# Moving the second layer norm's statistics of layer 1 out of the attention loop and into the normalisation phase, by chunks

**Profile.** The page is one execution under the profiler, slowest core; times in us unless marked ns, Lnnn a source line. Parts: engine busy times, 40 slices in busy tenths (PEclk is TensorE's granted clock), DMA queues, the critical chain, the costliest instruction groups (busy, mean ns, idle before and its releaser), DMA issues. The chain is left out here.

```text
span 1229.9 us, 40087 instructions
## 1 busy us (share of the span) xinstructions
PE 1005.9 (82%) x16123; PEld 804.0 (65%) x16123; DVE 802.4 (65%) x1636; ACT 780.4 (63%) x1706; POOL 779.9 (63%) x807
## 2 busy tenths in 40 slices
PE   6789999999999964698776387799976599999970
PEld 4467777777777763698666243565644579988870
DVE  6678888887887858410000277699977747676775
ACT  5355555555655633687556475577764689988983
POOL 6667687688677530477777410788860178888864
PEclk9789999999999987799999699799997789999995
DMA  4733232222321025211112500200009411111117
GB/s 131 157 71 55 51 58 54 54 53 53 60 52 26 8 54 171 77 53 51 51 53 52 158 1 1 73 7 6 6 4 241 122 46 45 44 47 47 42 34 211
DMA packets 120840, 79.32 MB, mean 64 GB/s; under 512 B 44144, under 2 KB 111120, under 8 KB 120528
## 3 DMA queue, kind: packets, MB, share of 16 engines
q1 hardware_dynamic: 111568, 58.12, 20.8%
q0 software_dynamic: 9088, 18.63, 5.1%
HBM read 58.15 MB, written 17.76 MB: 62 GB/s over the span
## 5 line engine op out<-in xcount | busy, mean ns | idle before, releaser
L2075 ACT ACTIVATE act_x_m<-ps_h_x_m,fc_bias_x_m 128x256 f32<-128x256 f32 (+1 forms) x480 | 185.2, 470 | 66.5 <-PE ps_h_x_m L2014 60.5
L2014 PE MATMUL ps_h_x_m<-x_T_x_m,fc_x_m 128*128 128x256 f32 (+1 forms) x960 | 205.2, 365 | 4.4 <-ACT x_T_x_m L2083 2.3
L967 ACT ACTIVATE probT<-ps_t 128x512 f32<-128x512 f32 (+1 forms) x208 | 118.6, 594 | 140.8 <-PE ps_t L795 139.6
L2186 POOL DMA_INDIRECT x_rows_x_m<-h_dram,token_m x142 | 140.2, 987 | 96.5 <-POOLq L1709 57.0
L2014 PEld LDWEIGHTS ps_h_x_m<-x_T_x_m,fc_x_m 128*128 128x128 f32 x960 | 166.7, 196 | 23.9 <-issue 6.3
L2196 POOL DMA_INDIRECT y_dram<-y_x_m,dest_m x142 | 142.0, 1000 | 48.0 <-issue 40.6
L2033 PE MATMUL ps_o_x_m<-proj_x_m,act_x_m 128*128 128x128 f32 x1136 | 144.5, 279 | 33.0 <-DVE y_x_m L2121 25.4
L2033 PEld LDWEIGHTS ps_o_x_m<-proj_x_m,act_x_m 128*128 128x128 f32 x1136 | 133.8, 193 | 42.2 <-ACT act_x_m L2075 26.7
L717 POOL TENSOR_TENSOR rel_y<-rel_raw,own_rows 128x1024 f32<-128x1024 f32 x64 | 130.6, 2045 | 22.6 <-ACT rel_raw L975 22.6
L897 DVE TENSOR_REDUCE neg_max<-ps_s 128x8 f32<-128x512 f32 (+1 forms) x64 | 95.4, 1491 | 67.8 <-PE ps_s L780 67.7
L2121 DVE TENSOR_TENSOR y_x_m<-ps_o_x_m,out_rows_m 128x256 f32<-128x256 f32 (+1 forms) x40 | 15.8, 394 | 164.2 <-DMA y_dram<-y_x_m,dest_m 120.9
(11 more groups left out here) (309 smaller groups left out, 2118.6 us busy)
## 6 DMA issues: line engine op xcount, KB each, us to landing
q_spread<-q_dram SPq DMA_DIRECT2D x256, 64.0 KB
got_m<-y_dram SPq DMA_DIRECT2D x32, 256.0 KB, 5.0
h_dram<-h_rows_m SPq DMA_DIRECT2D x16, 256.0 KB, 2.4
x_rows_x_m<-h_dram,token_m POOLq DMA_INDIRECT x142, 2.6
y_dram<-y_x_m,dest_m POOLq DMA_INDIRECT x142, 2.3
x<-L_attn_x SPq DMA_DIRECT2D x8, 256.0 KB, 3.8
q_dram<-qT SPq DMA_DIRECT2D x8, 256.0 KB, 12.0
gates<-gate_dram SPq DMA_DIRECT2D x16, 128.0 KB, 4.3
```

What stands on the lines that cost most here:

```text
L967: act.activation(probT[to:to + n, store(m, ch), :, (2 * j + s) % 4, :], ps_t[row:row + n, t % 2, :].rearrange("p (g c) -> p g c", g=GROUPS ...
L2014: m = pe.matmul(ps_h[:, l, g, f % 2, 0:w], fc[:, slot, l, f * P:(f + 1) * P], x_T[:, slot % 2, 0:w], start=True, stop=True)
L2075: m = act.activation(out[:, slot % 2, f, 0:w], ps_h[:, l, g, f % 2, 0:w], ACT.Tanh if l else ACT.Gelu, scale=0.5 if l else 1.0, bias=fc_bi ...
L2186: pool.indirect_dma_start(out=x_rows[:, slot, h, :], out_offset=None, in_=k.h_dram, in_offset=bass.IndirectOffsetOnAxis(ap=r.token[:, c:c ...
```

**Starting point.**

- time, median of 3 runs: 1231.63 us (1230.49 to 1233.41)
- profiled execution: 1231.63 us, span 1229.9 us
- busy over the span: PE 82%, DVE 65%, ACT 63%, POOL 63%
- second attention, 800 to 910 us: PE 102.6, DVE 102.3, ACT 81.2, POOL 90.3 us busy of 110; granted clock 1.00
- normalisation of layer 1, 921 to 941 us: PE 14.7, DVE 12.2, ACT 12.4 us busy of 20; granted clock 0.83
- four tiles normalised: VectorE 1.10 us (layer 1 here), ScalarE 1.65 us (another phase)
- square root, reciprocal of 4 columns: 0.29 us, 0.17 us
- modulation of a chunk, each copy of rows: 1.02 us, 0.40 to 0.44 us

**Task.**

```python
def _layernorm(x, axis=-1, eps=1e-05):
    m = jnp.mean(x, axis=axis, keepdims=True)
    v = jnp.var(x, axis=axis, keepdims=True)
    return (x - m) / jnp.sqrt(v + eps)
...
    h = _layernorm(x, axis=-1) * (1 + ca) + sa
    x = x + ga * _L1_attn_ref(h, L1_attn_wq, L1_attn_bq, L1_attn_wk, L1_attn_bk, L1_attn_wv, L1_attn_bv, L1_attn_wo, L1_attn_bo, L1_attn_wi1, L1_attn_bi1, L1_attn_wi2, L1_attn_bi2)
    h = _layernorm(x, axis=-1) * (1 + cb) + sb
    x = x + gb * _L1_ffn_ref(h, L1_ffn_Wr, L1_ffn_br, L1_ffn_Wi, L1_ffn_bi, L1_ffn_Wg, L1_ffn_bg, L1_ffn_Wo, L1_ffn_bo, L1_ffn_gamma, L1_ffn_beta)
```

**Change tried.** The statistics leave the loop of the second attention. `norm_phase` gets a flag `counted`, true for layer 0 only, where the order of the work stays what it was. For layer 1 each chunk's statistics are computed in the phase itself, one chunk ahead; square root and reciprocal are taken for 4 columns at a time; and the odd chunks are normalised by ScalarE (scale and bias, with a shift that VectorE computes), the even ones by VectorE. The statistics read the same x as before.

```diff
--- before.py
+++ after.py
@@ -74,7 +74,7 @@
         self.eng.wait_ge(self.sem, self.n)
 
 
-def norm_phase(nc, k, name, layer, beside, r):
+def norm_phase(nc, k, name, layer, beside, r, counted):
 
     with ExitStack() as ctx:
         def sb(n, s, dt=F32):
@@ -83,24 +83,38 @@
         def sem(n):
             return phase_semaphore(nc, k, n + name)
 
-        std, rstd = sb("std", [P, NT]), sb("rstd", [P, NT])
+        stats = sb("stats", [P, 4, 6])
+        std, rstd, shift = sb("std", [P, NT]), sb("rstd", [P, NT]), sb("shift", [P, NT])
         normed = sb("normed", [P, 3, CH])
         ident_w = sb("ident_w", [P, C + E])
         ps_out = ctx.enter_context(nc.psum_tensor("ps_out" + name, [P, 2, CH], F32))
         ps_rows = ctx.enter_context(nc.psum_tensor("ps_rows" + name, [P, 3, CH], F32))
-        std_ready = sem("std_ready")
-        rstd_ready, normalised = sem("rstd_ready"), sem("normalised")
+        stats_ready, var_ready, std_ready = sem("stats_ready"), sem("var_ready"), sem("std_ready")
+        rstd_ready, shift_ready, norm_dve, norm_act = sem("rstd_ready"), sem("shift_ready"), sem("norm_dve"), sem("norm_act")
         back, h_ready, rows_turned, ident_copied = sem("back"), sem("h_ready"), sem("rows_turned"), sem("ident_copied")
         block = ctx.enter_context(nc.Block())
         beside(block)
+        LAG = 0 if counted else 1
+
         def chunk(c):
 
             return 0 <= c < NCH
+
+        def by_act(c):
+
+            return not counted and c % 2 == 1
+
+        def wait_normed(eng, c):
+
+            if by_act(c):
+                eng.wait_ge(norm_act, c // 2 + 1)
+            else:
+                eng.wait_ge(norm_dve, c + 1 if counted else c // 2 + 1)
 
         @block.tensor
         def _(pe):
             def turn_back(c):
-                pe.wait_ge(normalised, c + 1)
+                wait_normed(pe, c)
                 wait(pe, h_ready, c - 1)
                 for j in range(4):
                     m = pe.transpose(ps_out[:, c % 2, j * P:(j + 1) * P], normed[:, c % 3, j * P:(j + 1) * P], k.ident[:, :])
@@ -125,35 +139,75 @@
 
         @block.vector
         def _(dve):
+            def statistics(n):
+                wait(dve, var_ready, n)
+                dve.nop(nofuse=True)
+                for j in range(4):
+                    m = dve.bn_stats(stats[:, j, :], k.x[:, 4 * n + j, :])
+                m.then_inc(stats_ready, 1)
+                dve.wait_ge(stats_ready, n + 1)
+                dve.nop(nofuse=True)
+                for j in range(4):
+                    m = dve.bn_aggr(k.moments[:, 4 * n + j, :], stats[:, j, :])
+                m.then_inc(var_ready, 1)
+
+            def invert(i, cols):
+                dve.wait_ge(std_ready, i + 1)
+                dve.reciprocal(rstd[:, cols], std[:, cols]).then_inc(rstd_ready, 1)
+                dve.wait_ge(rstd_ready, i + 1)
+
             def normalise(c):
+                if by_act(c):
+                    cols = slice(4 * c, 4 * c + 4)
+                    dve.scalar_tensor_tensor(out=shift[:, cols], in0=k.moments[:, cols, 0], scalar=-1.0,
+                                             in1=rstd[:, cols], op0=ALU.mult, op1=ALU.mult).then_inc(shift_ready, 1)
+                    return
                 wait(dve, back, c - 2)
                 dve.nop(nofuse=True)
                 for j in range(4):
                     t = 4 * c + j
                     m = dve.tensor_scalar(normed[:, c % 3, j * P:(j + 1) * P], k.x[:, t, :],
                                           k.moments[:, t, 0:1], rstd[:, t:t + 1], ALU.subtract, ALU.mult)
-                m.then_inc(normalised, 1)
+                m.then_inc(norm_dve, 1)
 
             def copy_rows(c):
                 dve.wait_ge(rows_turned, 2 * c + 2)
                 dve.tensor_copy(r.rows[:, 4 * c + 2:4 * c + 4, :],
                                 ps_rows[:, (2 * c + 1) % 3, 0:2 * (C + E)].rearrange("p (j c) -> p j c", j=2)).then_inc(r.rows_dve, 1)
 
-            dve.wait_ge(std_ready, 1)
-            dve.reciprocal(rstd[:, :], std[:, :]).then_inc(rstd_ready, 1)
-            dve.wait_ge(rstd_ready, 1)
-            for n in range(NCH + 2):
+            if counted:
+                invert(0, slice(0, NT))
+            for n in range(NCH + LAG + 2):
                 if n == 2:
                     dve.tensor_copy(ident_w[:, 0:C], k.ident[:, :]).then_inc(ident_copied, 1)
                     dve.wait_ge(r.w_in, r.loads)
                     dve.tensor_copy(ident_w[:, C:C + E], r.w[:, :]).then_inc(ident_copied, 1)
-                if chunk(n):
-                    normalise(n)
-                if chunk(n - 2):
-                    copy_rows(n - 2)
+                if not counted and chunk(n):
+                    statistics(n)
+                c = n - LAG
+                if chunk(c):
+                    if not counted:
+                        invert(c, slice(4 * c, 4 * c + 4))
+                    normalise(c)
+                if chunk(c - 2):
+                    copy_rows(c - 2)
 
         @block.scalar
         def _(act):
+            def deviations(i, cols):
+                if not counted:
+                    act.wait_ge(var_ready, i + 1)
+                act.activation(std[:, cols], k.moments[:, cols, 1], ACT.Sqrt, bias=k.eps[:, 0:1]).then_inc(std_ready, 1)
+
+            def normalise(c):
+                act.wait_ge(shift_ready, c // 2 + 1)
+                wait(act, back, c - 2)
+                for j in range(4):
+                    t = 4 * c + j
+                    m = act.activation(normed[:, c % 3, j * P:(j + 1) * P], k.x[:, t, :], ACT.Identity,
+                                       scale=rstd[:, t:t + 1], bias=shift[:, t:t + 1])
+                m.then_inc(norm_act, 1)
+
             def modulate(c):
                 act.wait_ge(back, c + 1)
                 for s in range(CH // T):
@@ -167,12 +221,18 @@
                 act.activation(r.rows[:, 4 * c:4 * c + 2, :], ps_rows[:, 2 * c % 3, 0:2 * (C + E)].rearrange("p (j c) -> p j c", j=2),
                                ACT.Copy).then_inc(r.rows_act, 1)
 
-            act.activation(std[:, :], k.moments[:, :, 1], ACT.Sqrt, bias=k.eps[:, 0:1]).then_inc(std_ready, 1)
-            for n in range(NCH + 2):
-                if chunk(n - 1):
-                    modulate(n - 1)
-                if chunk(n - 2):
-                    copy_rows(n - 2)
+            if counted:
+                deviations(0, slice(0, NT))
+            for n in range(NCH + LAG + 2):
+                if not counted and chunk(n):
+                    deviations(n, slice(4 * n, 4 * n + 4))
+                c = n - LAG
+                if chunk(c) and by_act(c):
+                    normalise(c)
+                if chunk(c - 1):
+                    modulate(c - 1)
+                if chunk(c - 2):
+                    copy_rows(c - 2)
 
 
 TABLES = 2 + 2 * TB
@@ -1337,7 +1397,6 @@
         row_sum, row_inv = sb("row_sum1", [P, 2, 2, H]), sb("row_inv1", [P, 2, 2, H])
         inv_wide, inv_y = sb("inv_wide1", [P, 2, 2, H, HD]), sb("inv_y1", [P, T])
         y_T = sb("y_T1", [P, 2, T])
-        stats = sb("stats_x1", [P, 2, 6])
         gates, wo = sb("gates1", [P, B, 2, C]), sb("wo_b1", [P, 2, C])
         ps_s = ctx.enter_context(nc.psum_tensor("ps_s1", [P, 4, CH], F32))
         ps_t = ctx.enter_context(nc.psum_tensor("ps_t1", [P, 2, CH], F32))
@@ -1347,7 +1406,7 @@
         score, maxed, subbed, expd, summed = (sem(n) for n in ("score1", "maxed1", "subbed1", "expd1", "summed1"))
         turned, copied, inv_ready, inv_spread = (sem(n) for n in ("turned1", "copied1", "inv_ready1", "inv_spread1"))
         y_done, inv_copied, y_ready, projd = (sem(n) for n in ("y_done1", "inv_copied1", "y_ready1", "projd1"))
-        added, biased, stats_ready = sem("added1"), sem("biased1"), sem("stats_ready_x1")
+        added, biased = sem("added1"), sem("biased1")
         gates_in, wo_ready = sem("gates_in1"), sem("wo_ready1")
         values_clear, probs_clear, k_copied = sem("values_clear1"), sem("probs_clear1"), sem("k_copied1")
         half_done, quarter_done = sem("half_done1"), sem("quarter_done1")
@@ -1492,17 +1551,6 @@
                 xs = k.x[:, 2 * b:2 * b + 2, :]
                 dve.tensor_tensor(xs, ps_g[:, out_at:out_at + 2 * P].rearrange("p (u c) -> p u c", u=2), xs, ALU.add).then_inc(added, 1)
 
-            def statistics(b):
-                dve.wait_ge(added, b + 1)
-                dve.nop(nofuse=True)
-                for u in range(2):
-                    s = dve.bn_stats(stats[:, u, :], k.x[:, 2 * b + u, :])
-                s.then_inc(stats_ready, 1)
-                dve.wait_ge(stats_ready, b + 1)
-                dve.nop(nofuse=True)
-                for u in range(2):
-                    dve.bn_aggr(k.moments[:, 2 * b + u, :], stats[:, u, :])
-
             for m in range(ROUNDS + 4):
                 b, u = m // 2, m % 2
                 if exists(m):
@@ -1515,9 +1563,6 @@
                     row_sums(m - 1)
```

(5 more changed lines are left out.)

**After the run.** Change in run time: +0.92%.

| | before | changed |
|---|---|---|
| time, median | 1230.76 us (1228.33 to 1233.41, 6 runs) | 1243.95 us (1239.73 to 1245.79, 6 runs) |
| ratio, 95% interval | | 1.0092 (1.0067 to 1.0116), about +11.3 us (the medians differ by 13.2 us) |
| span of the profiled execution | 1229.9 us | 1240.1 us (1242.04 us measured) |
| start of the span to the attention's first row maximum | 774.9 us | 771.5 us |
| second attention, start of the first row maximum to start of the last addition | 144.40 us | 146.47 us |

The kernel became slower, by more than the range allowed. Ahead of the attention both kernels do the same work in the same order, and this stretch took 771.5 to 779.5 us over the eight kernels of this document; so the parts from the attention on are compared, not whole spans.

The account below looks back on a forecast made before the run. The TensorE and ScalarE loop was taken to bound the attention, VectorE's summed work (ScalarE close behind) the normalisation phase. +4.6 - 0.9 gave about +3.7 us, perhaps half a microsecond more for TensorE: 1235.7 us, range 1233.0 to 1239.0.

Parts of the forecast that it names:

- The statistics were free in the attention: Second attention: statistics, 10.7 us in all, fill slack left by the TensorE and ScalarE loop; removing them there saves nothing.
- The rival: Second attention: VectorE gates it, most of 10.7 us is saved, kernel about 1226 us; chance of faster 0.08.
- Only the tail is saved, about 0.9 us: End of the second attention: only the last sample's statistics, behind the last addition, lie on the path; about 0.9 us saved.
- The phase grows by 4.6 us, by the sum of VectorE's work: Second layer's normalisation phase: VectorE needs 4.8 us per two chunks; end at about 23.7 us against 19.1, 4.6 us more.
- the sum of work: Normalisation phase: summed durations give VectorE 18.5 us for eight chunks to the last shift; the drain ends at about 23.7 us.
- TensorE at half clock may add half a microsecond: TensorE, less dense and now and then at half clock, may add half a microsecond to the net of about +3.7 us.

**Why the prediction was wrong: right about the attention, 5.9 us short in the normalisation phase.**

**The statistics were free in the attention: right.** VectorE was 93% busy there, yet two rounds took 8.59 us with and without the statistics, which the first rounds of the trace of before already showed. After the change, steady rounds without them still took 8.59 us. From the first row maximum to the last addition the attention took 144.40 us with statistics and 144.38 to 144.40 us in five variants of the changed kernel without. The changed kernel's own profile shows 146.47 us, with the 2.07 us lost before the fourth round, where neither kernel runs statistics. The rival, that VectorE sets the pace and up to 10.7 us would be saved, is out.

**Only the tail is saved, about 0.9 us: right.** From the last addition to the phase's start it took 1.63 us before and 0.71 us after, 0.92 us less.

**The phase grows by 4.6 us, by the sum of VectorE's work: wrong, and this step is what missed.** It grew by 10.5 us, from 20.06 to 30.56. The durations summed were about right: up to the last shift VectorE was busy 17.5 us of the 18.5 us forecast, and ScalarE 4.3 to 4.5 us for two chunks where 4.7 us was said (the single durations add up to 5.1 us, but its neighbouring instructions overlap by 0.1 us). What failed was the step from "VectorE has 4.8 us of work for two chunks and ScalarE 4.7" to "so two chunks take 4.8 us": from shift to shift they took 6.82, 5.83 and 5.58 us. Each engine takes its queue in order, and the queues form a ring: VectorE's shift, ScalarE's normalisation of the odd chunk (1.65 us), TensorE's turn (transpose) and product, VectorE's copy of that product, then the next statistics and shift. VectorE stood before those copies 9.0 us in the phase, 4.8 us of it (2.17, 0.71 and 1.93 us) before the last shift. Behind the first two of these waits stood statistics, behind the third the last shift, and none of them needed anything from TensorE.

**The main cause, shown:** with the same work and VectorE's copy moved one step later the phase fell from 30.56 to 26.18 us, the wait before the copies from 9.0 to 4.9 us, and the last shift came 19.2 us after the start, where the sum of work had said 18.5 and the changed kernel took 24.1. So 4.4 us of the 5.9 that the forecast lacked went with VectorE's in-order wait for TensorE. The granted clock was 0.80 instead of 0.72 in that kernel; by the kernel with TensorE's idle time filled, told below, an estimated 1 us of the 4.4 at most is the clock's, and 2.6 us were already gained when the statistics of the fifth chunk began, behind a first product that ran at half clock (2.18 us) in both kernels. The Trainium skill, "PSUM — Partial Sum Buffer", section "Engine vs sequencer instructions", states that the queues of ScalarE and VectorE are strict FIFO and that matmuls complete in program order. For VectorE the trace agrees: ready statistics were held 2.17 us behind a waiting copy. Of the other 1.5 us, 0.7 lie before the last shift and 0.8 behind it; their cause was not tested.

**The two parts of the cost.** The split of the phase with the statistics left in the attention cost 4.9 us (phase 24.94 us). There two chunks took 4.59 us, of which ScalarE was busy 4.2 to 4.4 us and VectorE 2.3 us, where the kernel before took 3.14 us: with half of the normalisations ScalarE became the full engine. The statistics in the phase cost 5.6 us more, though they hold VectorE for about 10 us (eight chunks at 1.26 us). With all chunks normalised by VectorE, which then was 22.4 us busy instead of 18.8, the phase was 27.87 us, 2.7 us shorter, and a chunk took 2.92 us without a wait for another engine; the granted clock was 0.88 there, so some of the 2.7 us may be the clock's. So the sum of work held where one engine was full, and failed where two engines with nearly equal sums passed work to each other in order.

**"TensorE at half clock may add half a microsecond": the size fits, within wide bounds.** The granted clock fell from 0.83 to 0.72 in the phase. Filling TensorE's idle time brought it to 0.89 and seven of the eight products to 1.09 to 1.19 us, and the phase lost 0.4 us. Early in the phase this kernel ran 0.7 us behind the changed one, with fillers in the way, and then gained 1.2 us at the fifth product, so the clock's worth is estimated at 0.4 to 1.2 us.

**What stays open.** Each phase length comes from one execution. Modulating first on ScalarE gave 1.2 us alone, at a higher granted clock (0.83), and left only 0.4 us of the later copies' 4.4 us when both were done (phase 30.19 us, granted clock 0.77); which share of that is order and which clock was not separated. TensorE's own order, the product of one chunk ahead of the turn of the next, was not tried. And from the first routing instruction to the end the one profile of before took 288.9 us and those of all seven others 290.2 to 291.6 us. That is 1.3 to 2.7 us beside the 9.6 us that the attention's end and the phase explain (10.5 - 0.92), and together they meet the measured +11.3 us. With a single profile of before, and a spread of 8 us over the eight profiles in the stretch ahead of the attention, which the change leaves alone, it is not known whether the change causes it.

**What to carry to other kernels.**

The sum of work said 24.7 us for a phase that took 30.6 us: it bounds a pipelined stage from below. Before moving work into one, write down for each engine what stands in its queue ahead of each wait, and follow the ring of waits once round; work that is ready should stand ahead of a wait for another engine, not behind it. A busy share of 93% doesn't show that an engine sets the pace; two stretches of one trace, with and without a piece of its work, can. A reordering that frees one queue can close the ring through the next, as modulating first did, so orders have to be tried together and not only one by one.

**What was not expected of the hardware.**

Nothing new beyond sizes: TensorE's idle gaps in the stretched phase were enough for the granted clock to fall to 0.50 from 919 to 930 us of the span, and products of eight matmuls took 2.0 to 2.2 us there instead of 1.09, yet this cost the phase little, since TensorE was waiting in any case.
